# A two-layer graph network on one core: set-up and node counting in one block, and GpSimd's program of the first edge stage written out

**Profile.** The page is one execution under the profiler, slowest core; times in us unless marked ns, Lnnn a source line. Parts: engine busy times, 40 slices in busy tenths (PEclk is TensorE's granted clock), DMA queues, the critical chain, the costliest instruction groups (busy, mean ns, idle before and its releaser), DMA issues. The chain is left out here.

```text
span 2185.6 us, 36770 instructions
## 1 busy us (share of the span) xinstructions
PE 1713.6 (78%) x9170; PEld 1421.0 (65%) x9170; DVE 1529.4 (70%) x4923; ACT 1038.7 (48%) x2746; POOL 1254.4 (57%) x1337
## 2 busy tenths in 40 slices
PE   2748777877645497988979755548999999999995
PEld 1427666666523386777867554437888888888884
DVE  3978878877758633774457677767888887777773
ACT  0005444444336661668246556644455555555553
POOL 0017777777657677667766455657775555545412
PEclk9979999899855598999999989979999999999998
DMA  2956766666654255884589657746676766777753
GB/s 67 319 175 198 218 210 207 214 208 212 199 106 103 66 152 110 97 94 94 155 98 95 91 168 225 231 165 213 211 245 227 232 211 178 190 188 187 191 176 111
DMA packets 200270, 373.64 MB, mean 171 GB/s; under 512 B 54492, under 2 KB 138510, under 8 KB 198970
## 3 DMA queue, kind: packets, MB, share of 16 engines
q0 software_dynamic: 65600, 127.71, 29.1%
q1 hardware_dynamic: 132186, 193.36, 28.3%
q10 hardware_dynamic: 2368, 51.20, 7.2%
HBM read 231.20 MB, written 196.67 MB: 196 GB/s over the span
## 5 line engine op out<-in xcount | busy, mean ns | idle before, releaser
L1494 PE MATMUL banks<-upd,wt 128*128 128x256 f32 x1568 | 373.1, 381 | 0.0
L1494 PEld LDWEIGHTS banks<-upd,wt 128*128 128x128 f32 x1568 | 300.0, 191 | 44.0 <-issue 0.3
L1421 POOL DMA_INDIRECT out<-big,first_dst x100 | 160.2, 1602 | 220.5 <-issue 122.0
L1014 POOL DMA_INDIRECT own_rows<-projected,pidx x200 | 189.0, 945 | 92.5 <-PE banks L1088 41.5
L936 POOL DMA_INDIRECT meta<-node_table,gidx x200 | 192.7, 963 | 70.3 <-issue 60.6
L1580 DVE TENSOR_TENSOR xs<-banks,xs 128x512 f32<-128x512 f32 x196 | 134.7, 687 | 98.5 <-PE banks L1494 98.2
L1433 ACT ACTIVATE h_m<-h_m,nmr_m,rstd_m 128x256 f32<-128x256 f32 x392 | 202.4, 593 | 0.4 <-DVE nmr_m L1575 0.4
L1079 PE MATMUL banks<-big,wt 128*128 (+1 forms) x800 | 192.5, 383 | 0.0
L1036 ACT ACTIVATE big<-summed_l 128x256 f32 (+1 forms) x200 | 81.5, 409 | 222.6 <-DVE summed_l L1128 222.6
L752 PE MATMUL banks<-wt,hT 128*128 128x256 f32 x800 | 186.8, 387 | 0.0
L1120 DVE TENSOR_TENSOR_SCAN maxima_l<-reset,maxima_l,banks 128x256 f32<-128x256 f32 (+1 forms) x200 | 138.5, 734 | 58.0 <-PE banks L1088 56.6
(11 more groups left out here) (269 smaller groups left out, 4027.6 us busy)
## 6 DMA issues: line engine op xcount, KB each, us to landing
xs<-out SPq DMA_DIRECT2D x98, 512.0 KB, 5.2
out<-xs SPq DMA_DIRECT2D x98, 512.0 KB, 3.3
out<-in_x ACTq DMA_DIRECT2D x50, 520.0 KB
projected<-own_rows SPq DMA_DIRECT2D x100, 256.0 KB, 2.2
out<-in_x ACTq DMA_DIRECT2D x24, 1000.0 KB
rows_f<-sorted_edges SPq DMA_DIRECT2D x50, 256.0 KB
same<-sorted_edges SPq DMA_DIRECT2D x50, 256.0 KB, 3.5
projected<-hrow SPq DMA_DIRECT2D x50, 256.0 KB, 2.2
```

Of the source, the lines that this page charges most:

```text
L1014: g.indirect_dma_start(out=rows[:, 2 * q + u, :], out_offset=None, in_=m.projected, in_offset=bass.IndirectOffsetOnAxis(ap=m.pidx[:, 2 * c ...
L1421: g.indirect_dma_start(out=m.out, out_offset=bass.IndirectOffsetOnAxis(ap=m.first_dst[:, t:t + 1], axis=0), in_=rows[:, t, :], in_offset=N ...
L1494: last = pe.matmul(ps[:, 2 + b, n * D:n * D + D], hT[:, c % 2, 2 * b + n, kh * P:kh * P + P], m.upd[:, kh, :], start=False, stop=True, ski ...
```

**Old kernel.**

- time, median of 3: 2181.25 us (2175.96 to 2181.59)
- profiled execution: 2187.35 us
- its span: 2185.6 us
- busy share: PE, DVE, ACT, POOL: 78%, 70%, 48%, 57%
- `setup`: 0 to about 53 us, the next stage's first work at 56.36
- `count_nodes`: 56.36 to about 152 us
- `rank_and_layer0`: 151.79 to about 590 us
- DVE in `count_nodes`, 56.3:135.0: busy 78.47 of 78.7 us, 400 instructions
- in 300:400, busy of 100 us: PE 78.16, DVE 78.91, ACT 45.31, POOL 71.89
- landing of the last bias load in `setup`: 45.50 us, where DVE's wait for it ends

**Computes.**

```python
h = relu(layernorm(x))
for l in range(3):                                   # L0: max aggregation
    xi, xj = h[src], h[dst]
    e = relu((xj - xi) @ thetas[l].T + xi @ phis[l].T)
    agg = segment_max(e, src, num_segments=N)        # nodes without edges: 0
    h = relu((agg - mean(agg)) * rsqrt(var(agg) + eps) * gammas[l] + betas[l])
x = x + h
h = relu(layernorm(x))                               # L1: Clifford message layer
m = clifford_linear(h[src] * rel[edge_type], msg_w, msg_b) * sigmoid(gate) * (deg_src[src] * deg_dst[dst]) ** -0.5
x = x + clifford_linear(h + segment_sum(m, dst), upd_w, upd_b)
```

**Change tried.** The two first stages become one block. VectorE makes the one-hot rows of 40 tiles right after the edge numbers are there, then does its part of the weights, then the other 60 tiles; TensorE has its transposes of the weights between tiles 48 and 49 of the count. ScalarE takes over the copies from PSUM and the bias work. The 24 copies from `x` to `out` are issued on ScalarE's queue as soon as the edge numbers are in, ahead of its other work, and one of the three lists of edge numbers is loaded from that queue. In `rank_and_layer0` GpSimd's loop is written out without registers, the gathers read their indices from `m.gidx` itself, and VectorE clears the tails of the rows. The count's tail (counts, scans, table) is the same work on other storage. The diff, cut:

```diff
         m.stage = -1
-        run(setup)
-        run(count_nodes)
+        run(ids_weights_and_counts)
         run(rank_and_layer0)
...
-    raw = m.big[:, 0:2 * 2 * L * D].rearrange("p (w l h k) -> p w l h k", w=2, l=L, h=2)
+    raw = sb("raw", [P, 2, L, 2, D], F32)
...
+    DS = 8
+    DVE_SPLIT, PE_SPLIT = 40, 48
+    hotd = sb("hotd", [P, DS, 2, LO], BF16)
+    room = m.same[:, :].bitcast(F32)
+    cntf = room[:, 0:4 * LO].rearrange("p (w h k) -> p w h k", w=2, h=2)
...
+    def load_ids(eng, w, v):
+        eng.wait_ge(init, 1)
+        eng.dma_start(ids[0:LAST, w, :], v[0:LAST * P].rearrange("(t p) -> t p", p=P)).then_inc(ids_in, 16)
+        eng.dma_start(ids[LAST:LAST + 1, w, 0:LASTN], v[LAST * P:E].rearrange("(a p) -> a p", a=1)).then_inc(ids_in, 16)
...
-            sp.wait_ge(init, 1)
-            for w, v in enumerate((m.src, m.dst, m.typ)):
-                sp.dma_start(ids[0:LAST, w, :], v[0:LAST * P].rearrange("(t p) -> t p", p=P)).then_inc(ids_in, 16)
-                sp.dma_start(ids[LAST:LAST + 1, w, 0:LASTN],
-                             v[LAST * P:E].rearrange("(a p) -> a p", a=1)).then_inc(ids_in, 16)
+            load_ids(sp, 0, m.src)
+            load_ids(sp, 2, m.typ)
...
+            sp.wait_ge(table_ready, 1)
+            for h in range(2):
+                sp.dma_start(m.node_table.rearrange("(h p k) w -> h p (k w)", h=2, p=P)[h],
+                             table[:, h, :, :].rearrange("p k w -> p (k w)")).then_inc(table_out, 16)
...
+            def hots(t, q, turn):
+                hot = m.hot[:, bass.ds(t, 1), :, :].rearrange("p a w k -> p (a w) k")
+                for w in range(2):
+                    v.tensor_scalar(hot[:, w, :], m.iota[:, :], m.hl[:, w, bass.ds(t, 1)], None, ALU.is_equal)
+                v.wait_ge(hots_used.sem, hots_used.free(t, DS))
+                settle(v, m)
+                for w in range(2):
+                    last = v.tensor_scalar(hotd[:, q, w, :], m.iota[:, :], m.hl[:, 2 + w, bass.ds(t, 1)], None, ALU.is_equal)
+                last.then_inc(hots_ready, 1)
+
+            staged(v, DVE_SPLIT, DS, (0, hots))
+
+            v.tensor_copy(m.srcf[:, :], pid[:, 0, :])
+            v.tensor_copy(m.numbers[:, :, :].rearrange("p t w -> p w t"), pid)
+            chain(v.tensor_copy(idc[:, 0:3, :], pid))
+            v.wait_ge(idf_ready, 1)
+            v.tensor_reduce(top[:, :], idf[:, 1, :], mybir.AxisListType.X, ALU.max).then_inc(top_ready, 1)
+            for w in range(2):
                 v.scalar_tensor_tensor(m.gidx[:, w, :], idc[:, w, :], float(N), idc[:, w, :], ALU.is_lt, ALU.mult)
             v.tensor_copy(m.gidx[:, 2, :], idc[:, 2, :])
-            v.wait_ge(top_ps, 1)
             v.wait_ge(w_in, 6 * 16)
             for l in range(L):
                 v.tensor_sub(raw[:, 1, l, :, :], raw[:, 1, l, :, :], raw[:, 0, l, :, :]).then_inc(wd_ready, 1)
...
+            v.wait_ge(gate_row, 1)
-                chain(v.scalar_tensor_tensor(rowb[0:RT, 3, :], relr[0:RT, t, 0:D], 1.0, rowb[0:RT, 1, :], ALU.mult, ALU.mult,
-                                             accum_out=gz[0:RT, 1 + t:2 + t]))
+                last = v.scalar_tensor_tensor(rowb[0:RT, 3, :], relr[0:RT, t, 0:D], 1.0, rowb[0:RT, 1, :], ALU.mult, ALU.mult,
+                                              accum_out=gz[0:RT, 1 + t:2 + t])
+                chain(last)
...
+            staged(v, TILES - DVE_SPLIT, DS, (0, lambda t, q, turn: hots(t + DVE_SPLIT, q, turn)))
+
             v.wait_ge(cnt_ps, 1)
...
+        @block.scalar
+        def _(a):
+            load_ids(a, 1, m.dst)
+            a.wait_ge(ids_in, 6 * 16)
+            for k in range(EARLY):
+                part = slice(k * COPY_EARLY, (k + 1) * COPY_EARLY)
+                a.dma_start(m.out[part, :], m.x[part, :]).then_inc(m.copied, 16)
+            a.wait_ge(b_in, 17 * 16)
+            a.activation(m.updb[:, :].rearrange("p (c b) -> p b c", b=4), rowb[:, 2, :].rearrange("p (b c) -> p b c", b=4), ACT.Copy)
+            a.activation(rowb[:, 1, :].rearrange("p (b c) -> p b c", b=4), rowb[:, 0, :].rearrange("p (c b) -> p b c", b=4),
+                         ACT.Copy).then_inc(gate_row, 1)
+            for h in range(2):
+                last = a.activation(bcols[:, h, :], m.ones[:, :], ACT.Copy, scale=bcol[:, h:h + 1])
+            last.then_inc(bc_ready, 1)
+            for n in range(2 * L):
+                a.wait_ge(w_ps, n + 1)
+                l, w = n // 2, n % 2
+                a.activation(m.wt[:, l, w, :, :], ps[:, 4 + n % 2, :].rearrange("p (h k) -> p h k", h=2), ACT.Copy).then_inc(w_used, 1)
+            a.wait_ge(cl_ps, 1)
+            a.activation(m.upd[:, :, :].rearrange("p h (c b) -> p h b c", b=4),
+                         ps[:, 4, :].rearrange("p (h b c) -> p h b c", h=2, b=4), ACT.Copy).then_inc(kup_ready, 1)
+            a.wait_ge(gate_z, 1)
+            a.activation(relr[0:RT, :, D], gz[0:RT, 1:5], ACT.Sigmoid, bias=gz[0:RT, 0:1]).then_inc(gate_s, 1)
+            a.wait_ge(msg_ps, 1)
+            a.activation(m.msg[:, :, :], ps[:, 5, :].rearrange("p (h k) -> p h k", h=2), ACT.Copy)
+            a.activation(m.msgb[:, :], ps[:, 4, 0:D], ACT.Copy)
...
+            staged(pe, PE_SPLIT, DS, (0, count))
+            pe.wait_ge(wd_ready, L)
+            for n in range(2 * L):
+                l, w = n // 2, n % 2
+                if n >= 2:
+                    pe.wait_ge(w_used, n - 1)
+                for kh in range(2):
+                    for oh in range(2):
+                        last = pe.transpose(ps[:, 4 + n % 2, kh * D + oh * P:kh * D + oh * P + P],
+                                            raw[:, w, l, oh, kh * P:kh * P + P], m.ident[:, :])
...
+            pe.wait_ge(cl_ready, 1)
+            pe.wait_ge(w_used, 2 * L)
...
+            staged(pe, TILES - PE_SPLIT, DS, (0, lambda t, q, turn: count(t + PE_SPLIT, q, turn)))
+            pe.matmul(ps[:, 7, 3 * P:3 * P + 1], m.ones[:, :], m.ones[:, 0:1], start=True, stop=True).then_inc(cnt_ps, 1)
...
         @block.gpsimd
         def _(g):
-            for j in range(TS):
-                g.memset(row[j][:, C_META:SW], 0.0)
-
-            def gather(c, q, turn):
-                g.wait_ge(scattered[q], turn * 32)
-                for u in range(2):
-                    last = g.tensor_copy(gi[2 * q + u][:, :], m.gidx[:, 0:2, bass.ds(c * 2 + u, 1)].rearrange("p w a -> p (w a)"))
-                last.then_inc(idx_ready, 1)
-                g.wait_ge(idx_ready, c + 1)
-                settle(g, m)
-                for j in (2 * q, 2 * q + 1):
+            def gather(c):
+
+                q = c % SLOTS
+                if c >= SLOTS:
+                    g.wait_ge(scattered[q], c // SLOTS * 32)
+                for u in range(2):
+                    t, j = 2 * c + u, 2 * q + u
                     for w, to in enumerate((row[j][:, C_X:C_X + D], xd[j][:, :])):
                         g.indirect_dma_start(out=to, out_offset=None, in_=m.x,
-                                             in_offset=bass.IndirectOffsetOnAxis(ap=gi[j][:, w:w + 1], axis=0)).then_inc(gathered[q], 16)
-
-            def scatter(c, q, turn):
+                                             in_offset=bass.IndirectOffsetOnAxis(ap=m.gidx[:, w, t:t + 1], axis=0)).then_inc(gathered[q], 16)
+
+            def scatter(c):
+                q = c % SLOTS
                 g.wait_ge(row_ready, c * 2 + 2)
-                settle(g, m)
                 for j in (2 * q, 2 * q + 1):
                     g.indirect_dma_start(out=m.sorted, out_offset=bass.IndirectOffsetOnAxis(ap=place[j][:, 0:1], axis=0),
                                          in_=row[j][:, :], in_offset=None).then_inc(scattered[q], 16)
 
-            staged(g, CHUNKS, SLOTS, (0, scatter), (5, gather))
+            steps(CHUNKS, (0, scatter), (5, gather))
             for q in range(SLOTS):
                 g.wait_ge(scattered[q], len(range(q, CHUNKS, SLOTS)) * 32)
 
@@ -595,6 +587,8 @@
             chain = Chain(v, dve_own)
             v.sem_inc(occ_done.sem, occ_done.ahead)
             v.sem_inc(compared.sem, compared.ahead)
+            for j in range(TS):
+                v.memset(row[j][:, C_META:SW], 0.0)
```

More of the change, by code:

```diff
@@ L221, in program, with ids_weights_and_counts @@
         run(nodes_and_messages)
-def setup(nc, m):
+def ids_weights_and_counts(nc, m):
     sb, sem, ps = m.sb, m.sem, m.psum
+    m.hot = m.big[:, 0:TILES * 2 * LO // 2].bitcast(BF16).rearrange("p (t w k) -> p t w k", t=TILES, w=2)
     ids = sb("ids", [TILES, 3, P], I32)
     idf = sb("idf", [TILES, 3, P], F32)
-    raw = m.big[:, 0:2 * 2 * L * D].rearrange("p (w l h k) -> p w l h k", w=2, l=L, h=2)
[L230 to L238, removed]
+    raw = sb("raw", [P, 2, L, 2, D], F32)
+    cliff = sb("cliff", [P, 2, 2, D], F32)
+    relr = sb("relr", [P, 4, D + 1], F32)
+    rowb = sb("rowb", [P, 4, D], F32)
+    bcol = sb("bcol", [P, 2], F32)
+    bcols = sb("bcols", [P, 2, P], F32)
+    gz = sb("gz", [P, 8], F32)
+    iotai = sb("iotai", [P, LO], I32)
```

(175 more changed lines are left out.)

**Effect.** The edit hardly moved the run time (-0.46%).

The changed kernel takes 2167.48 us (median of 9 runs, 2163.39 to 2177.41) against 2178.87 us before (9 runs, 2175.96 to 2181.61): the ratio is 0.9954, 95% interval 0.9941 to 0.9968. That is 11 us faster, where 77 us were forecast (2181.25 - 2104), and the time lies outside the range.

A forecast was written before the change was run, and what follows sets the result against it. The prediction took VectorE to bound the first two stages and GpSimd the third. Savings of 36 and 50 us, together 86, gave a clean 2095 us; 9 us for late loads made it 2104 us, range 2086 to 2140.

The forecast's parts named there:

- GpSimd's program of the third stage: Third stage: GpSimd sets the pace at 8.75 us a chunk; removing 1.17 us of copies and wait saves 50 us.
- Counting beside the set-up: First two stages: one-hots start at about 13 us, third stage begins at about 115 us instead of 151.8, 36 us less.
- The allowance for late loads: Small loads VectorE needs after tile 40 may land later beside the early copies; 9 us allowed in the likeliest case.
- The prediction's strongest rival: First stage: small loads queue behind 32 KB packets, biases at about 90 us, end about 160; 2190 us, slower chance 0.02.
- Its other half: Third stage: the written-out program brings nothing because VectorE's chain sets 8.75 us by itself; part of the 2190 us case.

**Why the prediction was wrong.**

**The main cause.** The change moved 24.6 MB of DRAM-to-DRAM copies ahead of the weight and bias loads, and these loads then came 71 to 73 us late (weights 91.89 against 19.10 us, the second group 107.85 against 36.38, biases 117.31 against 45.50). VectorE, which needs them after the 40th tile of the count, stood idle 45.07 + 14.07 + 9.86 = 69.0 us in the joint block that replaces the first two stages. With the same copies moved to a later stage the third stage begins at 114.0 us instead of 183.6, which is 69.6 us; with the copies alone moved early in the old kernel, it takes 73.0 us more. So the kernel took 2167.48 us where 2104 were forecast.

**GpSimd's program of the third stage: right.** It was forecast that GpSimd sets the pace with 8.75 us for a chunk, that taking 1.17 us of index copies and waiting away brings it to about 7.6 us, and that this saves 50 us. The changed kernel has 7.70 us for the same stretch of the trace and 7.88 us as the mean of 45 chunks (8.78 before), and the stage lasts 409.4 instead of 457.0 us, 47.7 us less. This part alone, put on the old kernel, took 2136.05 us against 2180.64 us, 44.6 us less. Which of its three edits (index copies, loop without registers, row tails on VectorE) brings it was not separated; the rows show the copies and their wait gone.

**Counting beside the set-up: right, where nothing disturbs it.** Starting the one-hots at about 13 us and moving 7 us of other work in between was to bring the third stage forward from 151.8 to about 115 us. The one-hots start at 13.63 us, and with the copies out of the way the work in between takes 6 us and the stage begins at 114.0 us, 37.8 us earlier.

**The allowance for late loads: the step that failed.** The prediction named the contention between the copies and the loads and gave it 9 us in the likeliest case, without a row behind the number. It measured 69.6 us. The sum from the stage boundaries is then -37.8 + 69.6 - 47.7 = -15.9 us, against -11.4 us in the medians and -18.8 us in the two spans; forecast was -36 + 9 - 50 = -77 us. That the kernel was still faster by over 0.3%, to which the prediction gave a chance of 0.95, was a narrow thing (0.46%): two gains of 85.5 us happened to outweigh a loss of 69.6 us. The prediction's strongest rival put the biases at about 90 us and the block's end at about 160 us. In this it had the mechanism and was still too mild: the biases landed by 117.31 us and the block ended near 183. Its other half, that the written-out program brings nothing, did not come true.

The prediction had most of the numbers for a better size. It took one 32 KB packet as 1.6 us, and 768 of them on 16 engines are 48 for each engine. The six weight loads of 256 KB are 1,536 rows of 1 KB, 96 for each engine. If the small queue gets one packet for each packet of the copies, only half of the weights can be in when the copies end, at about 88 us; an estimate by this alone puts the weights some 70 us later than 19.10 us, and they came 72.8 us later. The missing piece is the turn of one for one, which the trace of the changed kernel shows. What the prediction did not name is the issue side. While the copies ran, the queue that issues the small loads was held as well: one issue took 25.51 us, the next two 25.17 and 12.40 us, and from 89.11 us on each took 0.60 us again. So when the copies were through, at about 88 us, most of the small loads behind the weights were not yet issued, and the last bias load was issued at 114.81 us, against 43.29 us in the kernel before. Of VectorE's three waits the first is for a load whose issue began at 16.13 us and that landed at about 92; the other two, 23.9 us, end just behind late issues.

**Turns or bandwidth.** The Trainium skill, page "DMA: Bandwidth & Descriptors", section "Queues, rings and completion order", says that each DMA engine goes round between the queues that have work and changes only after a whole packet, which can hold many descriptors. The trace agrees with the turns: counted in its packets, the copies' queue and the small loads' queue are one for one, 417 against 416 from 45 to 86 us, and 401 against 402 from 45 to 84 us in the old kernel with the copies alone moved early. Since a packet of the copies is 32 KB and one of the weight loads 1 KB, the copies had 95.8% of the engines' time and the small loads 4.1%. With the copies in 4 KB pieces it was 2437 against 2416 packets from 13 to 45 us, and the small queue moved 1.74 instead of 0.33 MB (from 60 to 83 us it was 1927 against 835; why is open). The piece is still not everything: VectorE's waits fell only from 69.0 to 59.4 us and the kernel took 2151.72 us, and one issue of a small load took 27.31 us. How the issuing queue is held, by full rings or otherwise, was not separated.

**No order of the copies that was tried is free.** Issued after the weights, they left the loads alone (VectorE waited for none of them) but held the write of the node table: the next stage began at 146.7 us, 32.7 us later than without copies there, and the kernel took 2129.82 us, the fastest of all that were run. Moved to the stage of layers 1 and 2 they cost 60.9 us there, and the kernel took 2159.88 us. Where they stood in the old kernel, beside the pure counting that needed no transfer until 146 us, they were hidden: the last of them were done by 135 us. The old barrier between the first two stages cost VectorE an idle start, but it kept the bulk behind the small loads. The joint block with the copies issued right behind the last small load, at about 44 us instead of 63, or with fewer of them there, was not run.

**What to carry to other kernels.**

When a change moves a bulk copy, look at every small transfer that will be in flight beside it and at which engine waits for it. Do not ask how much bandwidth is left over. Count packets: here a small load got one packet for each packet of the bulk, so weight loads that were all there 8 us after the first issue on idle engines took up to 76 us each behind 24.6 MB. A stage in which compute needs no transfer is the place for the bulk, and a merge of two stages has to keep it there. A saving on an engine that has no idle time, with a second engine that waits for it in each step, can be summed from the rows; for contention that no row shows, give a range that reaches from nothing to the whole length of the bulk transfer.

**What the runs showed that was not expected.**

A queue that issues small loads can stand still because another queue's bulk is running. An issue of a 16 KB load took 0.60 us with no bulk beside it. With 32 KB pieces beside it single issues took 25.51, 25.17 and 12.40 us, with 4 KB pieces 1.21 us (19.40 / 16) on average and later once 27.31 us. And the same 24.6 MB of copies cost 69.6 us at the head of the joint block, 32.7 us at its tail and 60.9 us in the layers' stage. At the head and in the layers' stage that is most of the 77 us that they last in the changed kernel (10.7 to about 88 us), though the engines that waited needed only a few small transfers.
